# LayerNorm's division moved behind the weight product, f16 adjacency products, and a last output chunk in three pieces

### Which function is being tuned?

```python
h = jnp.maximum(_layernorm(x, axis=-1), 0.0)            # 1250 nodes x 512 features
x = x + _L0_gnn_ref(h, ...)      # graph attention, then silu and 8 spline bases times weights
h = jnp.maximum(_layernorm(x, axis=-1), 0.0)
x = x + _L1_gnn_ref(h, L1_gnn_W, L1_gnn_b, L1_gnn_gamma, L1_gnn_beta, edge_index)

def _layernorm(x, axis=-1, eps=1e-05):
    m = jnp.mean(x, axis=axis, keepdims=True)
    v = jnp.var(x, axis=axis, keepdims=True)
    return (x - m) / jnp.sqrt(v + eps)

def _L1_gnn_ref(x, W, b, gamma, beta, edge_index):
    ...                                # edges and self loops; norm = dinv[src] * dinv[dst]
    for l in range(3):
        h = x @ W[l].T
        agg = jax.ops.segment_sum(h[src] * norm[:, None], dst, num_segments=N) + b[l]
        mean = jnp.mean(agg, axis=0)
        var = jnp.mean((agg - mean) ** 2, axis=0)
        xn = (agg - mean) * jax.lax.rsqrt(var + BN_EPS)
        x = jax.nn.relu(gamma[l] * xn + beta[l])
    return x
```

### Which lines change?

LayerNorm's centered values go into the weight product of layer 0 undivided; the square root of the variance is taken per node tile (rows of the tile on partitions, LNS as weights against one column of ones), and its inverse is multiplied into the factor with which Y leaves PSUM. Groups 0 and 1 are rectified and split within the spline stage, and their mean products stand one unit earlier. Y is stored as two f16 parts, with a power of two in its factor (worked out from norms of the weights and a bound on the inputs) that is divided out again where Z leaves PSUM. The adjacency products read C16 itself, to which GpSimd adds the identity; the widening is gone, XT stays in SBUF, and the residual's trip to DRAM and back is gone. Y and Z change places in the PSUM banks. The three layers are written out, not looped. The last chunk of the last layer is rectified, added and stored in three column pieces.

```diff
+PIECES = [(c, 0, N) for c in range(DC - 1)] + [(DC - 1, g * G, min((g + 1) * G, N)) for g in range(NG)]
+LN_TILES = ((0, 6), (6, 10))
-        YH = at("YH", Z4, [NT, D], F32R)
-        YL = at("YL", Z4 + 5120, [NT, D], F32R)
+        YH = at("YH", Z4, [NT, D], F16)
+        YL = at("YL", Z4 + 2560, [NT, D], F16)
...
-                sp.dma_start(C16[:, 0:NT - 1, :], c16_dram[:, 0:NT - 1, :]).then_inc(c16_in, 16)
-                sp.dma_start(C9[:, :], c16_dram[:, NT - 1, :]).then_inc(c16_in, 16)
-                sp.dma_start(x1_dram.rearrange("(c p) n -> p c n", p=P), XT[:, :, 0:N]).then_inc(x1_out, 16)
-            sp.dma_start(XR[:, :, 0:N], x1_dram.rearrange("(c p) n -> p c n", p=P)).then_inc(xr_in, 16)
+                sp.dma_start(C16[:, :, :], c16_dram).then_inc(c16_in, 16)
+            for i, (c, n0, n1) in enumerate(PIECES):
+                sp.wait_ge(out_set, i + 1)
+                sp.dma_start(outT[c * P:(c + 1) * P, n0:n1], Z[:, c, n0:n1]).then_inc(stored, 16)
...
+            def gw_squared(l, out):                       # ScalarE, once a layer
+                nc.scalar.activation(out[:, :], GWf[:, :, :].rearrange("p c o -> p (c o)"), ACT.Square,
+                                     accum_out=gsx[:, l, 0:1]).then_inc(gw_squares, 1)
+            def deviations(i):
+                nc.scalar.activation(rsd[:, t], bank[:, VAR_BANKS[i], 0:t.stop - t.start], ACT.Sqrt, bias=tiny[:, 1:2],
+                                     scale=1.0 / D).then_inc(ln_std, 1)
...
-            def normalized(g):
-                    ins = V.tensor_tensor(y, y, rst[:, g % 2, :], ALU.mult)
+            def inverse(i):
+                V.reciprocal(rsd[:, t], rsd[:, t])
+                V.tensor_tensor(dvl[:, 0, t], dvl[:, 0, t], rsd[:, t], ALU.mult).then_inc(ln_inv, 1)
+            def feature_scale(l):                         # VectorE, ten small operations with drains, once a layer
+                V.tensor_copy(ywork[:, :], bank[:, SUM_BANK[l], 0:2])
...
+                V.tensor_scalar(dvl[:, l, :], dvc[:, :], yscale[:, l:l + 1], None, ALU.mult).then_inc(gw_scale, 1)
...
-                        V.tensor_tensor(Z[:, c, g * G:(g + 1) * G], bank[:, YB + u % YB, 0:G],
-                                        dvb[:, g * G:(g + 1) * G], ALU.mult).then_inc(z_out, 1)
+                        V.scalar_tensor_tensor(Z[:, c, g * G:(g + 1) * G], bank[:, u % YB, 0:G], yback[:, l:l + 1],
+                                               dvb[:, g * G:(g + 1) * G], ALU.mult, ALU.mult).then_inc(z_out, 1)
...
+            def variances(i):
+                for t in range(t0, t1):
+                    ins = mm(bank[:, VAR_BANKS[i], t - t0:t - t0 + 1], LNS[:, t * P:(t + 1) * P], ones[:, 0:1],
+                             start=True, stop=True)
+            def weight_norm(l):
+                mm(bank[:, SUM_BANK[l], 0:2], ones[:, :], gsx[:, l, :], start=True, stop=True).then_inc(gw_sums, 1)
...
                     unit(g, u, turn_unit(n))
+                    if g == 2 and t == TURNS - 3:
+                        weight_norm(0)
+                        means(0)
+                        means(1)
                     unit(g, u + 1, turn_unit(n) + 1)
-                    if g == 2 and t == TURNS - 3:
-                        means(0)
-                        means(1)
                     if g == 2 and t == TURNS - 2:
                         variances(0)
-                        variances(1)
-            means(2)
-            pe.wait_ge(xpads_zero, 2)
-            pe.wait_ge(kan_copied, NG + 1)
...
+                if l == 0:
+                    for t in range(NT):
+                        pe.wait_ge(x_low, min(NG, -(-(t + 1) * P // G)))
+                        pe.wait_ge(y_low, t + 1)
+                        for c in range(DC):
+                            feature(t, c)
+                        if t == 1:
+                            pe.wait_ge(kan_copied, NG + 1)
+                            means(NG - 1)
+                        if t == LN_TILES[0][1] - 1:
+                            variances(1)
...
-                                ins = mm(bank[:, YB + u % YB, 0:G], Y[:, j, o * P:(o + 1) * P],
-                                         CF[:, j, g * G:(g + 1) * G], start=(j == 0 and i == 0),
+                                ins = mm(bank[:, u % YB, 0:G], Y[:, j, o * P:(o + 1) * P],
+                                         C16[:, j, g * G:(g + 1) * G], start=(j == 0 and i == 0),
```

More of the change, by code:

```diff
@@ L79 @@
 LATE_TURN = (1, 2, 2, 3, 3, 4, 5, 6)
+XH_FREE = 9
+XL_FREE = 14
+LN_TILES = ((0, 6), (6, 10))
+MEAN_BANKS = (4, 5, 0)
+PIECES = [(c, 0, N) for c in range(DC - 1)] + [(DC - 1, g * G, min((g + 1) * G, N)) for g in range(NG)]
+VAR_BANKS = (6, 1)
+SUM_BANK = (7, 4, 4)
 def build(nc, x, xT, src_flat, dst_flat, WT, a_c, wk, gwT, gvec, outT):
     c16_dram = nc.dram_tensor("c16_scratch", (P, NT, NP), F16, kind="Internal").ap()
-    x1_dram = nc.dram_tensor("x1_scratch", (D, N), F32, kind="Internal").ap()
     with ExitStack() as ctx:
@@ L201, in build, with later_small @@
         assert base + 4 * z5[0] <= 229344, z5[0]
+        y5 = [used["iota"][0]]
+        def later_small(name, shape, dt=F32):
+            h = at(name, y5[0], shape, dt)
+            y5[0] = -(-used[name][1] // 8) * 8
+            return h
+        gsx = later_small("gsx", [LAYERS, 2])
+        gxw = later_small("gxw", [LAYERS - 1, 2])
+        gxj = later_small("gxj", [LAYERS - 1, 2, DC])
+        yscale = later_small("yscale", [LAYERS])
+        yback = later_small("yback", [LAYERS])
+        ywork = later_small("ywork", [2])
+        ywi = later_small("ywi", [2], I32)
+        dvl = later_small("dvl", [LAYERS, NT])
+        rsd = later_small("rsd", [NT])
+        assert y5[0] <= used["later"][1], y5[0]
         dT = at("dT", dvb_at, [2, P + 1], I32)
@@ L327, in build @@
         ln_var = sem("ln_var")
-        ln_y = sem("ln_y")
         x_high = sem("x_high")
         x_low = sem("x_low")
-        cf_copied = sem("cf_copied")
         cf_set = sem("cf_set")
         xpads_zero = sem("xpads_zero")
+        gx_set = sem("gx_set")
+        gw_squares = sem("gw_squares")
+        gw_sums = sem("gw_sums")
+        gw_scale = sem("gw_scale")
         gw_high = sem("gw_high")
@@ L448, in _ @@
                     sp.wait_ge(c16_out, 16)
-                    sp.dma_start(C16[:, 0:NT - 1, :], c16_dram[:, 0:NT - 1, :]).then_inc(c16_in, 16)
-                    sp.dma_start(C9[:, :], c16_dram[:, NT - 1, :]).then_inc(c16_in, 16)
-                    sp.wait_ge(kan_copied, NG + 1)
-                    sp.dma_start(x1_dram.rearrange("(c p) n -> p c n", p=P), XT[:, :, 0:N]).then_inc(x1_out, 16)
-            sp.wait_ge(y_done, LAYERS * NT)
-            sp.wait_ge(x1_out, 16)
-            sp.dma_start(XR[:, :, 0:N], x1_dram.rearrange("(c p) n -> p c n", p=P)).then_inc(xr_in, 16)
[L456 to L459, removed]
+                    sp.dma_start(C16[:, :, :], c16_dram).then_inc(c16_in, 16)
+            for i, (c, n0, n1) in enumerate(PIECES):
+                sp.wait_ge(out_set, i + 1)
+                sp.dma_start(outT[c * P:(c + 1) * P, n0:n1], Z[:, c, n0:n1]).then_inc(stored, 16)
+            sp.wait_ge(stored, 16 * len(PIECES))
         @block.gpsimd
@@ L504, in _ @@
             pool.wait_ge(wk_low, 2 * KB)
+            pool.wait_ge(gw_squares, 1)
             split_weights(0)
-            pool.wait_ge(k_used, NG * UNITS + RING)
-            nc.gpsimd.memset(XH[:, :, NGP:NP].bitcast(F32), 0.0).then_inc(xpads_zero, 1)
-            nc.gpsimd.memset(XL[:, :, NGP:NP].bitcast(F32), 0.0).then_inc(xpads_zero, 1)
+            pool.wait_ge(k_used, (NG - 1) * UNITS + RING + XH_FREE)
+            nc.gpsimd.memset(XH[:, :, N:NP].bitcast(F32), 0.0).then_inc(xpads_zero, 1)
+            pool.wait_ge(k_used, (NG - 1) * UNITS + RING + XL_FREE)
+            nc.gpsimd.memset(XL[:, :, N:NP].bitcast(F32), 0.0).then_inc(xpads_zero, 1)
+            pool.wait_ge(c16_in, 16)
             for t in range(NT):
-                pool.wait_ge(cf_copied, t + 1)
-                d = CF[:, t, t * P:(t + 1) * P]
-                nc.gpsimd.tensor_tensor(d, d.bitcast(F32), ident[:, :], ALU.add).then_inc(cf_set, 1)
+                d = C16[:, t, t * P:(t + 1) * P]
+                nc.gpsimd.tensor_tensor(d, d, ident16[:, :], ALU.add).then_inc(cf_set, 1)
             for l in range(1, LAYERS):
@@ L737, in _ @@
             turn_high(NG * TURNS - 1)
[L739 to L744, removed]
+            def gw_squared(l, out):
+                act.wait_ge(gw_in, 16 * (l + 1))
+                nc.scalar.activation(out[:, :], GWf[:, :, :].rearrange("p c o -> p (c o)"), ACT.Square,
+                                     accum_out=gsx[:, l, 0:1]).then_inc(gw_squares, 1)
@@ L746, in high_part, with width @@
+            def width(g):
+                return min((g + 1) * G, N) - g * G
             def high_part(g):
-                act.wait_ge(ln_y, g + 1)
```

(187 more changed lines are left out.)

68 lines of the change are left out of this document (31 added, 37 removed).

### Where does the old version spend its time?

The page is one execution under the profiler, slowest core; times in us unless marked ns, Lnnn a source line. Parts: engine busy times, 40 slices in busy tenths (PEclk is TensorE's granted clock), DMA queues, the critical chain, the costliest instruction groups (busy, mean ns, idle before and its releaser), DMA issues.

```text
span 659.7 us, 9148 instructions
## 1 busy us (share of the span) xinstructions
PE 601.7 (91%) x3641; PEld 431.0 (65%) x3641; DVE 466.3 (71%) x731; ACT 367.8 (56%) x487; POOL 35.0 (5%) x40
## 2 busy tenths in 40 slices
PE   3776797999999999999999999689999999999994
PEld 2545674555654555555555555368999899988993
DVE  7989998999668999996489755963445334452354
ACT  1797887766789998984698213158113313141121
POOL 2000510000000000000000002002200020000000
PEclk9897766999999999999999999899999999999998
DMA  8564400000040000000002000560100000003102
GB/s 289 195 192 130 202 1 0 2 0 2 1 156 0 2 1 1 0 1 1 1 0 65 1 0 1 189 230 1 64 1 1 0 1 1 0 0 101 54 39 116
DMA packets 11418, 33.75 MB, mean 51 GB/s; under 512 B 718, under 2 KB 1038, under 8 KB 11120
## 3 DMA queue, kind: packets, MB, share of 16 engines
q1 hardware_dynamic: 11376, 33.17, 14.3%
HBM read 24.78 MB, written 8.40 MB: 50 GB/s over the span
## 4 chain that ended last, share of the span: by engine, by line
PE 66%; DVE 3%; ACT 0%; DVEq 0%; issue 0%
PE bank L1518 32%; PE bank L1593 21%; PE bank L1562 12%; DVE XL L1239 1%; PE bank L1509 0%; DVE XT L1117 0%; DVE AGG L1233 0%; DVE AGG L1215 0%; DVE Z L1281 0%; ACT Z L808 0%; PE bank L1503 0%; DVE lnp L1202 0%; DVEq L1203 0%; DVE BHL L1102 0%; DVE kx L1070 0%
## 5 line engine op out<-in xcount | busy, mean ns | idle before, releaser
L1518 PE MATMUL bank<-BHL,WKh 128*128 128x418 f16 x1152 | 204.6, 339 | 1.2 <-DVE BHL L1102 1.2
L1518 PEld LDWEIGHTS bank<-BHL,WKh 128*128 128x128 f16 x1152 | 111.2, 97 | 94.6 <-DVE BHL L1102 1.6
L1593 PE MATMUL bank<-CF,YL 128*128 128x418 f32 x360 | 127.7, 355 | 0.0
L1593 PE MATMUL bank<-CF,YH 128*128 128x418 f32 x360 | 126.7, 352 | 0.0
L1294 DVE TENSOR_TENSOR Z<-bank,dvb 128x418 f32<-128x418 f32 x36 | 21.3, 593 | 69.1 <-PE bank L1593 69.1
L1593 PEld LDWEIGHTS bank<-CF,YL 128*128 128x128 f32 x360 | 67.7, 188 | 1.7
L1593 PEld LDWEIGHTS bank<-CF,YH 128*128 128x128 f32 x360 | 67.7, 188 | 1.0
L806 ACT ACTIVATE bnc<-bnm,tiny 128x1 f32<-128x1 f32 x12 | 3.5, 295 | 105.2 <-DVE bnm L1300 105.2
L1352 PE MATMUL bank<-OM,OR 128*128 128x160 f16 x320 | 32.2, 267 | 19.7 <-DVE OM L872 14.7
L1245 DVE SCALAR_TENSOR_TENSOR YL<-bank,dvc,YH 128x512 fp32r<-128x512 f32 x30 | 21.9, 747 | 38.5 <-ACT YH L787 38.5
L1562 PE MATMUL bank<-GWH,XH 128*128 128x512 f32 x120 | 48.3, 402 | 0.0
(11 more groups left out here) (203 smaller groups left out, 1027.0 us busy)
## 6 DMA issues: line engine op xcount, KB each, us to landing
WKf<-in_wk SPq DMA_DIRECT2D x9, 1024.0 KB, 5.4
c_scratch<-C SPq DMA_DIRECT2D x1, 3200.0 KB, 11.0
GWf<-in_gwT SPq DMA_DIRECT2D x3, 1024.0 KB, 5.3
C<-c_scratch SPq DMA_DIRECT2D x1, 2880.0 KB, 10.2
XT<-in_xT SPq DMA_DIRECT2D x1, 2500.0 KB, 8.8
x_scratch<-XT SPq DMA_DIRECT2D x1, 2500.0 KB, 16.0
XR<-x_scratch SPq DMA_DIRECT2D x1, 2500.0 KB, 9.2
outT<-Z SPq DMA_DIRECT2D x4, 625.0 KB, 3.1
```

What stands on the lines that cost most here:

```text
L1518: ins = mm(bank[:, 4 * (g % 2) + o, 0:G], lhs, rhs, start=(u == 0 and q == 0 and i == 0), stop=(u == UNITS - 1 and q == PAIR - 1 and i == 2))
L1593: ins = mm(bank[:, YB + u % YB, 0:G], Y[:, j, o * P:(o + 1) * P], CF[:, j, g * G:(g + 1) * G], start=(j == 0 and i == 0), stop=(j == NT - ...
```

### What were the times without the change?

| | |
|---|---|
| time, median of 3 runs | 662.9 us (662.31 to 663.33) |
| the profiled execution's own time | 661.48 us |
| its span | 659.7 us |
| mean granted TensorE clock | 0.957 of full speed |
| PE busy | 601.7 us (91%) |
| DVE busy | 466.3 us (71%) |
| ACT busy | 367.8 us (56%) |
| chain that ended last | PE 66% of the span: L1518 (splines) 32%, L1593 (adjacency) 21%, L1562 (weights) 12% |

### What happened to the run time?

Run time went down by 3.4%.

The kernel takes 640.41 us (639.96 to 641.66, 4 runs) where the one before takes 662.94 (662.31 to 663.33, 4 runs): a ratio of 0.9664, 95% interval 0.9647 to 0.9681, faster. The profiled execution took 639.96 us, its span is 638.2 us, 21.5 us less than before.

The account below looks back on a forecast made before the run. TensorE was taken to bound the kernel wherever the change acts. From 662.9 us, adjacency 9.9, seam net of spline-stage additions 8.1 and tail 1.0 came off, giving 643.9 us, range 640.5 to 648.5.

Parts of the forecast that it names:

- Adjacency: 240 products in each of three layers: f16 takes 42.6 us a layer, 3.3 less; three layers give 9.9 us.
- Seam: Last spline product to layer 0's first adjacency product: 39.2 us becomes 29.4, four variance products priced 1.5; 9.8 less.
- One explanation inside the seam: Before layer 0: products at a lower clock counted with two waits in the 39.2 us seam, against 27.2 needed.
- Additions to the spline stage: Inside the spline stage: six variance products 2.3 us for 1.4 before, weight norm 0.3, about 0.5 of waiting.
- Tail: Last chunk's relu, addition and store overlap by thirds, but three stores issue one behind another; given 1.0 us.
- The way to slower: TensorE's clock: one adjacency stage at half clock would add 42.6 us, 686.5 in all; slower had chance 0.03.

### Why was the prediction right on the whole, and where its steps failed?

The change made the kernel 22.5 us faster, 662.9 to 640.4 us. Two halves of about 10 us make up nearly all of it: the adjacency products stream faster in f16, and TensorE no longer stands still at the seam between the spline stage and layer 0. The forecast was 643.9 us, 19.0 less, with a range from 640.5: the time came out 0.1 us below it.

*Adjacency: size right, mechanism wrong.* The prediction gave 9.9 us for 720 products at 177 ns in place of 191, and with the f16 types alone the kernel before fell by 10.1 us, each layer from 45.86 to 42.42. But it said that the 188 ns load of an f32 weight tile set the 191 ns. It doesn't. With 320 instead of 418 columns the fp32r products came every 146.5 ns behind the same 188 ns loads, and with half of each weight tile, whose load record is 134 ns, they still came every 190.6. The columns set the pace of both types: f16 takes 0.416 ns a column, fp32r 0.454 in this loop, 8% more at 418 columns. The number came out because it was taken from a measured pace of f16 products of the same width, not from the loads. That 188 and 191 are near one another was chance. The Trainium skill, TensorE: Matmul & The Clock Gate, Back-to-back issue gap, gives N/2.4 + 2.5 ns at the full clock as the isolated gap of a product of N columns. By that formula the estimate is 135.8, 176.7 and 215.8 ns for 320, 418 and 512 columns. The trace agrees, and in streams in which every product has its own load: the f16 products here take 136.0, 176.8 and 215.7 ns (the last from 24 products that filled a wait, 5.34 us less the last one's 0.38, by 23). The same section has the spacing in a stream of loads and products set by both, with about 131 ns at 512 columns. These streams don't show that: 512 columns took 215.7 ns, and halving the fp32r weights moved the products only from 191.1 to 190.6.

*Seam: right, 10.3 us for the 9.8 predicted.* The path before was VectorE's: from the last spline product to the last group's sum of squares, 418.83 to 432.54, 13.7 us, in which TensorE did only the last group's mean and 12 of 120 weight products. Now these 12 (2.7 us) and the mean (0.7) stand in the stream, and 13.7 - 2.7 - 0.7 is 10.3. The second set of variance products costs about what the last group's one product cost before (0.79 for 0.97). The predicted seam was 0.5 us too long, mainly since it priced those four variance products at 1.5 us. With the order put back and all the rest of the change kept, the kernel took 658.5 us, 18 more. That is more than the 10.3 gained, since TensorE waited longer than in the kernel before and its slow products fell on the path, so the run shows that the order makes the gain, and the two traces show its size.

*One explanation inside the seam failed.* The prediction counted the products at a lower clock behind TensorE's first wait among the costs of the seam. With 24 filling products keeping TensorE busy through that wait in the kernel before, they ran at full clock, and the kernel was 1.5 us slower, not faster, as the lower clock had moved behind the second wait. They cost nothing before, because VectorE's sums came at 432.5 us either way. The sum didn't need that term, as it took the seam whole.

*Additions to the spline stage: mis-sized, 0.6 us for the 1.7 predicted.* The six new variance products took 1.23 us, not 2.3, in place of 1.41 us of the old ones. They had been priced at 188 ns for each of twelve loads, the same misreading of the load record; twelve products of one column came about 100 ns apart. The wait for the sums, asked for earlier, was 0.3 us.

*Tail: mis-sized, 1.8 us for the 1.0 predicted.* The overlap of rectifying and adding gave 0.3 us; the rest is the last store, which ends 2.3 us behind the last addition instead of 3.8. It moves a third of the chunk (about 1.1 us by the traces' transfers, 1.9 us for 3.0), and the third chunk's store no longer goes out 1.7 us ahead of it (about 0.4), which the prediction didn't count. That is read from the traces; no run undid it alone.

*Base.* The forecast started from the median, 662.9, and took its terms from a profiled execution of 661.48 us. The medians differ by 1.0 us more than the two profiled executions, which is 1.0 of the 3.5 us missed. The additions give 1.1, the tail 0.8, the seam 0.5, the adjacency 0.1.

*The way to slower* that the prediction named was a whole adjacency stage at half clock, for 42.6 us. It never came: the seam had no wait any more, and the granted clock stayed at full from 396 us to the last product. With the waits put back the clock did fall, to 0.50 behind each of them, but it came back within the weight products, and the price was about 6 us.

What stays open: why fp32r costs more a column. At 512 columns of the weight products it is 226.8 ns against 215.7 for f16, 5% and not 8%; the layout of the streamed rows differs between the two, and that wasn't tried.

### What carries over to other kernels?

A weight load's record can be as long as the spacing of the products and still set nothing; narrow the stream or the weights once before blaming it, or price a change from a measured stream of the type you go to. Where TensorE stands waiting for a chain on another engine, count the seam from the end of one stream to the start of the next and put independent tiles in it; products made faster inside such a wait gain nothing. After a wait, look at whether the slow products behind it are followed by another wait: only where they aren't does the clock cost time.

### What did the runs show of the hardware that was not expected?

A two-input f16 operation on VectorE stood still behind GpSimd's. In the kernel after, GpSimd's split of the weights moved ahead by 21 us, onto VectorE's work for the last spline units. The timelines of GpSimd and VectorE there:

```profile
386.12 4.52 POOL L512 TENSOR_TENSOR GWL<-GWf,GWH 128x2048 fp32r<-128x2048 f32 x1 [200.72 <-ACT GWH L787]
```

```profile
386.36 5.16 DVE L1111 TENSOR_TENSOR BHL<-kh,km 128x1672 f16<-128x1672 f16 x1 [1.80 <-PE bank L1560]
391.55 1.03 DVE L1117 TENSOR_TENSOR BHL<-kh,BHL 128x1672 f16<-128x1672 f16 x1
```

L1111, which prepares a spline feature, takes 1.03 us elsewhere and here 5.16: it ends 0.9 us behind GpSimd's operation. It did so at the same place in the run with TensorE's old order at the seam (5.16 us beside 4.51). The Trainium skill, GPSIMD Engine Reference, Specifications, has the SBUF interfaces shared with VectorE, with contention for VectorE's operations of two SBUF inputs; this trace agrees. It went the other way round too: of GpSimd's ten small additions in the seam of the kernel after, 0.43 us by their median, one took 2.07 us, and it ran beside VectorE's 1.92 us operation with two SBUF inputs (L1249) and ended 0.3 us behind it. The stall left the sums of the first two groups 0.7 us later than in the kernel before, and TensorE waited 0.3 us for them.

Behind waits of 4.0, 4.4, 6.0 and 7.1 us at this seam, in four places of three kernels, TensorE's granted clock went down to 0.50, 1.2 and not 2.4 GHz, and products of 512 columns stood about 426 ns apart, not 227. Behind the second wait of the kernel before, 2.0 us, the clock was full in its profiled execution. With the f16 types alone the same wait was 1.8 us and the clock fell to 0.50 behind it, which made that seam 1.6 us longer. So the clock behind a short wait differed between two executions in which TensorE's work up to it was the same. In the kernel before, the slow products happened to lie ahead of another wait.
